# A new order of the same pieces on every engine, in a block of linear attention and a quantised feed-forward

**Profile.** The page is one execution under the profiler, slowest core; times in us unless marked ns, Lnnn a source line. Parts: engine busy times, 40 slices in busy tenths (PEclk is TensorE's granted clock), DMA queues, the critical chain, the costliest instruction groups (busy, mean ns, idle before and its releaser), DMA issues.

```text
span 269.1 us, 3439 instructions
## 1 busy us (share of the span) xinstructions
PE 240.1 (89%) x1204; PEld 144.5 (54%) x1204; DVE 236.2 (88%) x497; ACT 159.2 (59%) x262; POOL 153.3 (57%) x118
## 2 busy tenths in 40 slices
PE   7999789999999997999999999998799999939770
PEld 7446644764576456565647556654466545624350
DVE  1399798889999998989979998999999999996962
ACT  2652437784478564886538754784369645635633
POOL 1064366666548562669745771567338864963871
PEclk9999999999999999999979997999999999997997
DMA  5940200025212732025902452055401640264022
GB/s 151 362 113 2 78 1 0 4 86 109 54 26 39 203 70 41 2 39 130 164 20 39 117 145 52 14 115 146 80 0 31 163 77 4 40 156 41 0 78 78
DMA packets 49473, 20.68 MB, mean 77 GB/s; under 512 B 38961, under 2 KB 49201, under 8 KB 49457
## 3 DMA queue, kind: packets, MB, share of 16 engines
q1 hardware_dynamic: 47824, 20.20, 32.4%
q10 hardware_dynamic: 1632, 0.27, 0.6%
HBM read 7.35 MB, written 4.19 MB: 43 GB/s over the span
## 4 chain that ended last, share of the span: by engine, by line
DVE 47%; PE 31%; ACT 7%; DMA 5%; POOL 5%; issue 2%; SPq 0%; ACTq 0%; POOLq 0%; DVEq 0%
DVE vbank L1136 9%; PE hbank L2063 7%; DVE hq L1149 6%; PE bbank L2034 5%; PE abank L2012 5%; DVE ksum L1177 5%; PE hbank L2061 4%; DVE vbank L1197 4%; PE bbank L2019 3%; DVE kf L1170 3%; DVE qf L1170 2%; PE dbank L2073 2%; DMA Wqkv_sb<-in_L_attn_Wqkv_dram 2%; DVE r L1252 2%; DVE h_inv L1144 2%
## 5 line engine op out<-in xcount | busy, mean ns | idle before, releaser
L2012 PE MATMUL abank<-xT,WqkvT 128*128 128x512 f32 x176 | 82.6, 600 | 4.2 <-DVE qf L1170 2.0
L408 POOL TENSOR_TENSOR h_round<-h,h_inv 128x1024 f16<-128x1024 f32 x32 | 64.6, 2019 | 34.3 <-DVE h_inv L1144 33.7
L668 ACT ACTIVATE h<-hbank 128x512 f32<-128x512 f32 x64 | 37.7, 599 | 29.7 <-PE hbank L2063 29.0
L2012 PEld LDWEIGHTS abank<-xT,WqkvT 128*128 128x128 f32 x176 | 31.4, 192 | 33.8 <-issue 24.6
L1136 DVE TENSOR_REDUCE vbank<-h 128x32 f32<-128x1024 f32 (+1 forms) x34 | 43.2, 1280 | 3.1 <-ACT h L668 3.0
L2063 PE MATMUL hbank<-w_fcT,xqT 128*128 128x512 bf16 x128 | 40.2, 397 | 0.0
L661 ACT ACTIVATE expz<-abank,zbias_neg 128x512 f32<-128x512 f32 x30 | 20.6, 687 | 27.2 <-PE abank L2012 27.2
L2073 PE MATMUL dbank<-w_prT,hT 128*128 128x256 bf16 x256 | 34.1, 277 | 1.5 <-ACT hT L700 1.0
L2073 PEld LDWEIGHTS dbank<-w_prT,hT 128*128 128x128 bf16 x256 | 24.9, 99 | 12.9 <-issue 6.8
L2034 PE MATMUL bbank<-WprojT,y 128*128 128x256 f32 x128 | 31.7, 380 | 0.0
L384 POOL TENSOR_TENSOR num<-qf,kvsum 128x512 f32<-128x512 f32 x16 | 20.3, 1274 | 17.1 <-DVE kvsum L1182 17.1
(11 more groups left out here) (105 smaller groups left out, 368.7 us busy)
## 6 DMA issues: line engine op xcount, KB each, us to landing
x_sb<-in_L_attn_x_dram SPq DMA_DIRECT2D x8, 512.0 KB, 4.0
out_dram<-o_sb SPq DMA_DIRECT2D x7, 512.0 KB, 3.2
h<-in_L_ffn_w_fc_dram SPq DMA_DIRECT2D x1, 1024.0 KB, 9.7
h<-in_L_ffn_w_proj_dram SPq DMA_DIRECT2D x1, 1024.0 KB, 11.0
Wqkv_sb<-in_L_attn_Wqkv_dram SPq DMA_DIRECT2D x3, 256.0 KB, 6.3
out_dram<-o_sb SPq DMA_DIRECT2D x4, 128.0 KB, 1.7
hT<-hq SPq DMA_TRANSPOSE x28, 3.1
Wproj_sb<-in_L_attn_Wproj_dram ACTq DMA_DIRECT2D x1, 256.0 KB, 7.2
```

The costliest lines, as they stand in the source:

```text
L408: nc.gpsimd.tensor_tensor(h_round[:, t % 2].rearrange("p (g j) -> p g j", j=BLOCK_K), h[:, t].rearrange("p (g j) -> p g j", j=BLOCK_K), h_ ...
L668: nc.scalar.activation(h[:, t, half * HALF:(half + 1) * HALF], hbank[half][:, :], ACT.Gelu).then_inc(s_h, 1)
L2012: last = nc.tensor.matmul(ps[:, :], WqkvT[:, k, e * P:(e + 1) * P], xT[:, k], start=(k == 0), stop=(k == CC - 1))
```

**Starting point.**

| what | value |
|---|---|
| time, median of 3 runs | 273.74 us (271.97 to 273.95) |
| the profiled execution's own time | 271.2 us |
| its span in the profile | 269.1 us |
| TensorE (PE) busy | 240.1 us, 89% |
| VectorE (DVE) busy | 236.2 us, 88% |
| ScalarE (ACT) busy | 159.2 us, 59% |
| GpSimd (POOL) busy | 153.3 us, 57% |
| chain of waits, by engine | DVE 47%, PE 31%, ACT 7%, DMA 5%, POOL 5% |

**Task.**

```python
# x: (2, 2048, 256); 16 heads of 16; hidden size 1024
qkv = einsum('btc,ec->bte', x, Wqkv) + bqkv
q = elu(q * scale) + 1 ;  k = elu(k * scale) + 1
k_cumsum = cumsum(k, axis=1) ;  kv_cumsum = cumsum(k * v, axis=1)
denom = clip(sum over the head of q * k_cumsum, 1e-3)
x1 = layernorm(x + (q * kv_cumsum / denom) @ Wproj.T + bproj)

def block_quant(v):            # blocks of 32 along the last dimension
    e = floor(log2(max(abs(block))))
    return round(block / 2**(e - 3)) * 2**(e - 3)

h   = gelu(block_quant(x1) @ block_quant(w_fc).T + b_fc)
out = layernorm(x1 + block_quant(h) @ block_quant(w_proj).T + b_proj)
```

**Modification.** Operations, tiles and transfers are the same. In the programs of all five engines, pieces change places, with the waits that this needs; some pieces use the other one of two PSUM banks. The steady part of the diff, around chunk 2, first GpSimd, then VectorE, then TensorE; the other chunks and the programs of ScalarE and of the transfers are changed in the same manner.

```diff
@@ GpSimd @@
             q_times_kvsum(3, 1)
             pool.wait_ge(s_hinv, 9)
             round_h(2, 0)
-            pool.wait_ge(s_ve2, 2)
-            rstd_2(ALL)
             pool.wait_ge(s_rs2, 2)
             shift_2(ALL)
+            pool.wait_ge(s_hinv, 10)
             round_h(2, 1)
+            pool.wait_ge(s_hinv, 11)
+            round_h(2, 2)
             pool.wait_ge(s_ve1, 4)
             rstd_1(ALL)
             pool.wait_ge(s_rs1, 4)
             shift_1(ALL)
-            round_h(2, 2)
+            pool.wait_ge(s_hinv, 12)
+            round_h(2, 3)
             pool.wait_ge(s_f[0], 9)
             q_times_ksum(4, 0)
             pool.wait_ge(s_xinv, 4)
             round_x(3, ALL)
-            pool.wait_ge(s_hinv, 12)
-            round_h(2, 3)
...
@@ VectorE @@
             h_power(2, 0)
-            aggregate_2(ALL)
+            dve.wait_ge(s_hexp, 9)
+            h_factor(2, 0)
+            dve.wait_ge(s_num, 8)
+            dve.wait_ge(s_recb, 8)
+            attention_out(3, 1)
             dve.wait_ge(s_h, 20)
             h_max(2, 1)
-            dve.wait_ge(s_hexp, 9)
-            h_factor(2, 0)
-            dve.wait_ge(s_recb, 8)
-            dve.wait_ge(s_num, 8)
-            attention_out(3, 1)
+            dve.wait_ge(s_hamax, 10)
+            h_power(2, 1)
+            dve.wait_ge(s_hround, 9)
+            quantise_h(2, 0)
+            dve.wait_ge(s_hexp, 10)
+            h_factor(2, 1)
             dve.wait_ge(s_h, 22)
             h_max(2, 2)
-            dve.wait_ge(s_hamax, 10)
-            h_power(2, 1)
+            dve.wait_ge(s_h, 24)
+            h_max(2, 3)
             dve.wait_ge(s_hamax, 11)
             h_power(2, 2)
-            dve.wait_ge(s_hexp, 10)
-            h_factor(2, 1)
-            mean_var_2(ALL)
+            dve.wait_ge(s_hround, 10)
+            quantise_h(2, 1)
             dve.wait_ge(s_hexp, 11)
             h_factor(2, 2)
-            dve.wait_ge(s_hround, 9)
-            quantise_h(2, 0)
-            dve.wait_ge(s_h, 24)
-            h_max(2, 3)
-            dve.wait_ge(s_z[1], 9)
-            feature(4, 1, 0, abank[0])
             dve.wait_ge(s_proj, 8)
             stats_1(ALL)
...
@@ TensorE @@
             project_out(3, 1)
+            project(4, 1, 0, abank[0])
+            down_bias(2, 0)
+            pe.wait_ge(s_hT[2], 48)
+            down(2, 0)
             project(4, 0, 0, abank[1])
+            pe.wait_ge(s_r2, 9)
+            down_bias(2, 1)
             pe.wait_ge(s_f[1], 9)
             project(4, 2, 0, abank[0])
-            pe.wait_ge(s_hT[2], 48)
-            down(2, 0)
+            pe.wait_ge(s_hT[0], 64)
+            down(2, 1)
...
```

More of the change, by code:

```diff
@@ L520, in _ @@
             shift_2(ALL)
-            pool.wait_ge(s_hinv, 15)
+            round_h(3, 0)
+            pool.wait_ge(s_hinv, 14)
+            round_h(3, 1)
+            pool.wait_ge(s_hq, 13)
             round_h(3, 2)
@@ L608, in _ @@
             shift_1(PAIR[1])
+            pool.wait_ge(s_xinv, 8)
+            round_x(7, PAIR[0])
             pool.wait_ge(s_xinv, 9)
             round_x(7, PAIR[1])
+            pool.wait_ge(s_ve2, 7)
+            rstd_2(ALL)
+            pool.wait_ge(s_rs2, 7)
+            shift_2(ALL)
             pool.wait_ge(s_hinv, 29)
@@ L890, in _ @@
             norm_2(1)
+            act.wait_ge(s_qkv[1], 9)
+            relu_negative(4, 1, 0, abank[0])
+            act.wait_ge(s_relu[1], 9)
+            exponential(4, 1, 0)
             act.wait_ge(s_qkv[0], 9)
@@ L896, in _ @@
             norm_1(3, ALL)
+            act.wait_ge(s_qkv[1], 10)
+            relu_negative(4, 1, 1, abank[1])
+            act.wait_ge(s_relu[1], 10)
+            exponential(4, 1, 1)
             act.wait_ge(s_qkv[0], 10)
@@ L1084, in _ @@
             gelu(7, 2, 1)
-            act.wait_ge(s_h_ps, 63)
+            act.wait_ge(s_out, 96)
+            act.wait_ge(s_sh2, 7)
+            norm_2(6)
+            act.wait_ge(s_hT_ps, 1)
+            copy_hT(7, 0, abank[0])
             gelu(7, 3, 0)
@@ L1285, in _ @@
             reciprocal(0)
-            sum_kv(0, 1)
+            w_scale(0)
+            dve.wait_ge(s_w_pow, 1)
+            quantise_w(0)
             dve.wait_ge(s_num, 1)
@@ L1353, in _ @@
             attention_out(1, 0)
+            dve.wait_ge(s_hamax, 2)
+            h_power(0, 1)
+            dve.wait_ge(s_recb, 4)
+            dve.wait_ge(s_num, 4)
+            attention_out(1, 1)
+            quantise_h(0, 0)
+            dve.wait_ge(s_hexp, 2)
+            h_factor(0, 1)
             dve.wait_ge(s_h, 6)
@@ L1367, in _ @@
             quantise_h(0, 1)
+            dve.wait_ge(s_h, 8)
+            h_max(0, 3)
             dve.wait_ge(s_z[1], 5)
-            feature(2, 1, 0, abank[1])
+            feature(2, 1, 0, abank[0])
             dve.wait_ge(s_hamax, 4)
             h_power(0, 3)
+            dve.wait_ge(s_hexp, 4)
+            h_factor(0, 3)
+            dve.wait_ge(s_z[0], 5)
+            feature(2, 0, 0, abank[1])
             dve.wait_ge(s_proj, 4)
@@ L1429, in _ @@
             attention_out(2, 0)
-            dve.wait_ge(s_hexp, 5)
-            h_factor(1, 0)
+            dve.wait_ge(s_num, 6)
+            dve.wait_ge(s_recb, 6)
+            attention_out(2, 1)
+            mean_var_2(ALL)
+            dve.wait_ge(s_hround, 5)
+            quantise_h(1, 0)
             dve.wait_ge(s_h, 12)
@@ L1462, in _ @@
             aggregate_1(ALL)
-            dve.wait_ge(s_mv1, 3)
+            h_factor(1, 2)
+            dve.wait_ge(s_hround, 6)
+            quantise_h(1, 1)
+            dve.wait_ge(s_h, 16)
+            h_max(1, 3)
+            dve.wait_ge(s_down, 5)
+            residual_2(1, 0)
+            dve.wait_ge(s_hamax, 8)
+            h_power(1, 3)
             mean_var_1(ALL)
+            dve.wait_ge(s_z[1], 7)
+            feature(3, 1, 0, abank[0])
             dve.wait_ge(s_hround, 7)
             quantise_h(1, 2)
-            dve.wait_ge(s_o, 1)
-            dve.wait_ge(s_down, 5)
-            residual_2(1, 0)
+            dve.wait_ge(s_hexp, 8)
+            h_factor(1, 3)
             dve.wait_ge(s_z[0], 7)
             feature(3, 0, 0, abank[1])
+            dve.wait_ge(s_f[1], 7)
             sum_k(3, 0)
@@ L1500, in _ @@
             stats_2(ALL)
+            multiply_kv(3, 1, abank[1])
             dve.wait_ge(s_den_ps, 4)
             clip_den(3)
+            dve.wait_ge(s_st2, 2)
+            aggregate_2(ALL)
             dve.wait_ge(s_den, 4)
             reciprocal(3)
-            sum_kv(3, 0)
+            dve.wait_ge(s_mv2, 2)
+            mean_var_2(ALL)
             sum_kv(3, 1)
@@ L1553, in _ @@
             residual_2(2, 0)
+            dve.wait_ge(s_hround, 11)
+            quantise_h(2, 2)
+            h_factor(2, 3)
+            dve.wait_ge(s_z[1], 9)
+            feature(4, 1, 0, abank[0])
+            dve.wait_ge(s_f[1], 9)
+            sum_k(4, 0)
             dve.wait_ge(s_z[0], 9)
             feature(4, 0, 0, abank[1])
+            dve.wait_ge(s_hround, 12)
+            quantise_h(2, 3)
+            dve.wait_ge(s_qkv[2], 9)
+            multiply_kv(4, 0, abank[0])
             dve.wait_ge(s_x1, 4)
@@ L1561, in _ @@
             x_factor(ALL)
-            dve.wait_ge(s_hround, 11)
-            quantise_h(2, 2)
+            dve.wait_ge(s_down, 10)
+            residual_2(2, 1)
+            sum_kv(4, 0)
+            dve.wait_ge(s_z[1], 10)
+            feature(4, 1, 1, abank[1])
+            dve.wait_ge(s_xround, 4)
+            quantise_x(ALL)
             dve.wait_ge(s_z[0], 10)
             feature(4, 0, 1, abank[0])
-            h_factor(2, 3)
-            dve.wait_ge(s_xround, 4)
-            quantise_x(ALL)
-            dve.wait_ge(s_z[1], 10)
-            feature(4, 1, 1, abank[1])
-            dve.wait_ge(s_down, 10)
-            residual_2(2, 1)
+            dve.wait_ge(s_down, 11)
+            residual_2(2, 2)
             dve.wait_ge(s_f[1], 10)
             sum_k(4, 1)
-            dve.wait_ge(s_hround, 12)
-            quantise_h(2, 3)
-            dve.wait_ge(s_down, 11)
-            residual_2(2, 2)
-            multiply_kv(4, 1, abank[0])
-            sum_kv(4, 0)
+            dve.wait_ge(s_qkv[2], 10)
+            multiply_kv(4, 1, abank[1])
             dve.wait_ge(s_kv, 10)
             sum_kv(4, 1)
+            dve.wait_ge(s_den_ps, 5)
+            clip_den(4)
+            dve.wait_ge(s_den, 5)
+            reciprocal(4)
+            residual_2(2, 3)
+            dve.wait_ge(s_r2, 12)
+            stats_2(ALL)
             dve.wait_ge(s_h, 26)
@@ L1606, in _ @@
             attention_out(4, 1)
-            aggregate_2(ALL)
+            dve.wait_ge(s_h, 28)
+            h_max(3, 1)
+            dve.wait_ge(s_h, 30)
+            h_max(3, 2)
+            dve.wait_ge(s_hamax, 14)
+            h_power(3, 1)
+            dve.wait_ge(s_hamax, 15)
+            h_power(3, 2)
             dve.wait_ge(s_hexp, 14)
             h_factor(3, 1)
-            dve.wait_ge(s_mv2, 3)
-            mean_var_2(ALL)
```

(238 more changed lines are left out.)

766 lines of the change are left out of this document (326 added, 440 removed).

**After the run.** Faster: a run takes 3.5% less time than it did.

The kernel with the new order takes 263.66 us in the median (261.93 to 263.88), the kernel before 272.86 us measured beside it: ratio 0.9653, 95% interval 0.9584 to 0.9722, so 9.2 us less. Some executions ran slower at a lower granted TensorE clock; the ratios leave them out, and as the profiled execution of the new order with extra operations that can be held was one of them (clock 0.945), only lengths of operations are taken from its profile, and its time is the median of the other three.

The account below looks back on a forecast made before the run. The prediction took VectorE, with 47% of the chain of waits, as the leading engine and TensorE as equally full; from 273.74 us it subtracted 5.7 us, half of the 11.6 us excess, giving 268.0 us, range 262.0 to 274.5.

Parts of the forecast that it names:

- The main cause: VectorE: hq and h_inv operations seem held until GpSimd lets the port go, together 11.6 us of 273.74.
- How the order does it: VectorE quantises one tile, then makes the next h_inv that GpSimd waits for; many 16-bit operations fall between GpSimd operations.
- I credit half the excess: VectorE: 5.7 us of 11.6 us credited, as TensorE is as full and much moved work waits for the same tiles.
- The excess: VectorE time above free lengths of 0.68 and 0.17 us: 6.6 us for hq, 5.0 for h_inv, together 11.6 us.
- These 16-bit operations: VectorE's hq multiplication and small h_inv operation, claimed to be held until GpSimd lets the port go; bounded by 11.6 us.
- The way to the other side: One exposed GpSimd rounding of 1.90 us per each of 8 chunks adds 15.2 us: 277.3 us; slower by over 1% 0.16.

**Why the prediction was right, and where it was not.**

The prediction said that some VectorE operations are held until GpSimd lets the port go, that 11.6 us are lost so, that the new order avoids many of these holds, and that half of the loss comes back at the end: 268.0 us, range 262.0 to 274.5. (Half of 11.6 is 5.8, not the 5.7 us it subtracted.) Measured were 263.66 us, against 272.86 for the kernel before.

**The main cause was named rightly and is shown.** The gain is the time that VectorE lost under holds: 12.8 us in the old order, 1.4 in the new. With the old order left as it was and the held operations given one input from PSUM, the kernel took 261.92 us against 271.33; with the same edit the new order took 263.97 us. Without holds the old order has no disadvantage left. In the other direction, with 31 small operations added to the new order the kernel took 283.29 us where they could be held and 264.34 us where they could not. GpSimd's own speed is not the cause: its roundings took 2019 ns in the mean in the old order and 2014 in the new.

**How the order does it** was right too: VectorE multiplies a tile and then makes the next h_inv, on which GpSimd's next rounding waits, and all 32 multiplications that write hq now take 672 to 693 ns; before, they took up to 2283.

**The size was wrong: "I credit half the excess", because TensorE is as full as VectorE.** Most of it came back. VectorE's busy time fell by 10.9 us and the span of the profile by 9.2, which is 84%. TensorE was no second floor: it was busy 89% of the span before and 90% after, and the span shrank all the same. A high share of a modelled busy time was taken for a limit that it isn't. (Its busy time went from 240.1 to 233.3 us, but the trace after has 12 matmul records fewer, 1192 against 1204, so this fall can't be read as work saved.) With 31 holds added, about 0.7 us of each us held reached the end.

**The excess was summed as if each hold stood alone: 6.6 us for hq and 5.0 for h_inv.** With an input from PSUM for the h_inv and x_inv operations alone, the kernel of the old order took 270.71 us against 272.44, and hq and xq grew by 3.7 us (28.4 to 30.4 and 5.6 to 7.3): most of the time that the small operations no longer lost, the multiplications behind them did. With an input from PSUM for the multiplications alone it took 263.08 us, all of the gain. The sum also left out 1.5 us of holds on xq and x_inv, the same two steps for x1.

**"These 16-bit operations" was the wrong trait.** The multiplications are still 16-bit when the powers of two come from PSUM; they are then never held and take 677 ns in the mean, as free ones do from SBUF (684). It is with the second input in SBUF that they are held. The Trainium skill, "SBUF — State Buffer", section "Who interferes with whom", states it so: a VectorE instruction with two SBUF inputs contends with a GpSimd instruction that reads SBUF, and one with at most one SBUF input outside the 2-port modes does not. The runs agree: 886 ns with both inputs in SBUF in the old order, 677 with one in PSUM. The h_inv operation has a single input and was held too, 1880 ns at the longest where 175 is its median; the same section counts such an operation from SBUF to SBUF among those that can take a 2-port mode, and as a subtraction from a constant in PSUM it took 180 ns in the mean.

**The way to the other side did not happen.** If the new order exposed one GpSimd rounding per chunk, the kernel was to become slower, 277.3 us. GpSimd's idle time before its roundings that h_inv ended fell from 33.7 to 20.6 us, and its share of the chain of waits stayed at 5%.

**TensorE's clock** does not explain it alone; how much of the 9.2 us went with it stays open. The profiled mean clock rose from 0.975 to 0.996. At 0.977 two executions of the old order took 270.59 and 270.73 us and one of the old order without holds 261.53. For the new order there is no such pair: its lowest clock was 0.985, at 263.88 us, and the kernel before took 268.27 to 270.53 us at 0.982 to 0.984, which is 4.4 to 6.7 us more. Whether the clock rose because TensorE waited less is not shown.

**What to carry to other kernels.**

When one kind of VectorE operation shows lengths from 0.68 to 2.3 us in one profile, compare its start with the GpSimd operations around it: what ends with them, or a fixed time after them, is held time. Here, with VectorE busy 88% of the span and first in the chain of waits (47%), most of it reached the end (9.2 us of the span for 10.9 us of busy time). There are two cures of equal worth here: place the operation between GpSimd operations by making the next of these wait for something that VectorE produces right behind it (263.66 us), or give the operation one input from PSUM and leave the order alone (261.92 us). Free the long operations first: here that brought the whole gain (263.08 us), while the short ones alone brought 1.7 us of 272.44 and passed their holds on to the long ones.

**What the runs showed of the hardware that was not expected.**

- A two-input multiplication with one input in PSUM was as fast as with both in SBUF, 677 against 684 ns for 128x1024 elements of 16 bits, and it runs beside GpSimd: begun 0.43 us into a rounding it took 0.68 us.
- A short operation is held as long as a long one: the longest h_inv of the old order took 1.88 us, 1.7 over its median, and the longest hq 2.28 us, 1.6 over its median. A 0.17 us operation placed inside a rounding took 1.05 us in the mean of 31.
- A hold works in both directions. In the old order GpSimd's roundings took 2019 ns in the mean, without the contending VectorE operations 1904, and behind a held hq the product of q and the running sum took 1.72 us where it takes 1.27 in the mean when nothing contends. The Trainium skill, "SBUF — State Buffer", section "Who interferes with whom", says that the order of issue decides who is blocked; the old order shows both in turn: a multiplication begun under a rounding waited for its end, and the GpSimd operation behind that rounding was drawn out while the multiplication ran.
- The new order didn't relieve GpSimd: its roundings still take 2014 ns. Where the two still meet it is mostly GpSimd that loses time, an estimated 3.5 us (32 roundings of 2014 ns against the free 1904), and h_inv only 1.4 us; GpSimd has idle time to spare.
